# A new order for the head and the drain of a gathered mix and quantised FFN

## The edit

- Head: the matrix keys and the diagonal move from the table's transfer to the head of `key`; `key` comes in two parts, the second (for tiles 2 and 3) behind x of tile 0 and the gate's inverse vector. The two inverse vectors come apart, one from SP, one from ACT. SP waits for the gather and writes it out ahead of w_up and x of tile 3. POOL clears `mix_all` before it waits for the tokens.
- Head, PE: 28 warm-up products, 3 more behind the first and the second selection, no fill. Tile 0's first half is transposed before tile 2's mix, its second half after it; ACT's copies follow that order. DVE builds the fourth choice before the second placement.
- The low-bit checks go from DVE (two in the head, one in the sixth turn of its loop) to ACT, as copies with a summed output: one between the last two tiles' quantisations, two after the last copy. The flag is raised after the last addition.
- Groups are tiles 0-3, 4-7, 8-9 and 10-11.
- The last two down products write the two banks of `qt_ps` instead of `o_ps` and no longer wait for the drain of the tile before; ACT instead of DVE copies `qm_t` of these tiles. PE, DVE and ACT get a written-out order for the last turns, with 36 more warm products on PE among them.

```diff
-    WARM_UP = 24
+    WARM_UP = 28
-    GROUP = 4
-    GROUPS = 3
+    GROUPS = ((0, 4), (4, 8), (8, 10), (10, 12))
+        def o_bank(t):
+            if t < TILES - 2:
+                return o_ps[:, :]
+            return qt_ps[1 - t % 2][:, :, :, :].rearrange("p a c r -> p (a c r)").bitcast(F32)
...
-            sp.dma_start(key[:, :], keys).then_inc(key_in, 16)
+            sp.dma_start(key[:, 0:first_keys], keys[:, 0:first_keys]).then_inc(key_in, 16)
             load(0)
+            spread(inv_gate_in, inv_in[:, 0, :], 0, T)
+            sp.dma_start(key[:, first_keys:], keys[:, first_keys:]).then_inc(more_keys_in, 16)
             load(1)
             load(2)
             load_weight(0, w_gate)
+            sp.wait_ge(picked_in, 16)
+            sp.dma_start(picked_dram, picked[:, :]).then_inc(picked_out, 16)
             load_weight(1, w_up)
             load(3)
-            sp.wait_ge(picked_in, 16)
-            sp.dma_start(picked_dram, picked[:, :]).then_inc(picked_out, 16)
...
+            nc.gpsimd.memset(mix_all[:, EARLY:TILES, :], 0.0).then_inc(mix_zero, 1)
             pool.wait_ge(token_in, 16)
             pool.indirect_dma_start(picked[:, :], None, mix_w,
...
-            nc.gpsimd.memset(mix_all[:, EARLY:TILES, :], 0.0).then_inc(mix_zero, 1)
...
+            def last_qm_out(t):
+                act.wait_ge(qmt_done, t + 1)
+                act.wait_ge(down_done, t - 1)
+                nc.scalar.activation(qm_t[t % 2][:, :, :], qmt_ps[:, t % 2, 0:IC, :], ACT.Copy,
+                                     bias=-float(OFFSET)).then_inc(qmt_out, 1)
+
+            def rest_in(m):
+                act.wait_ge(w_in[m], 16)
+                if m > 0:
+                    act.wait_ge(rest_done, m)
+                nc.scalar.activation(q[0][:, :, :].rearrange("p a b -> p (a b)"), low_bits(raw[0][:, m, :]), ACT.Copy,
+                                     accum_out=rest_most[:, m:m + 1]).then_inc(rest_done, 1)
...
-            for i in range(TILES + 6):
+            y_out(0)
+            y_out(1)
+            quantise(0)
+            first_q_out(0)
+            y_out(2)
+            first_q_out(1)
+            for i in range(3, TILES + 3):
...
+            quantise_mid(TILES - 2)
+            last_qm_out(TILES - 2)
+            rest_in(0)
+            quantise_mid(TILES - 1)
+            last_qm_out(TILES - 1)
+            rest_in(1)
+            rest_in(2)
...
+            down_out(TILES - 5)
+            gate_up_out(TILES - 1)
+            amax_mid(TILES - 2)
+            qm_out(TILES - 3)
+            intermediate(TILES - 1)
+            scales(TILES + 1)
+            down_out(TILES - 4)
+            amax_mid(TILES - 1)
+            scales(TILES + 2)
+            down_out(TILES - 3)
+            down_out(TILES - 2)
+            down_out(TILES - 1)
...
-                if t >= 1:
+                if 1 <= t < TILES - 2:
                     pe.wait_ge(ffn_done, t)
-                down_products(t % 2, 1).then_inc(down_done, 1)
+                if t >= TILES - 2:
+                    pe.wait_ge(qt_out, TILES + 1)
+                down_products(t % 2, 1, o_bank(t)).then_inc(down_done, 1)
...
             keep_warm(WARM_UP)
             select(0)
+            keep_warm(3)
             mix_in_batch(0)
             select(1)
+            keep_warm(3)
             mix_in_batch(1)
             select(2)
             select(3)
-            keep_warm(FILL)
-            for i in range(2, TILES + 6):
+            first_transpose(0)
+            mix_in_batch(2)
+            first_transpose(1)
+            for i in range(3, TILES + 3):
...
+            keep_warm(FILL)
+            transpose_mid(TILES - 2)
+            down(TILES - 3)
+            keep_warm(FILL // 2)
+            down(TILES - 2)
+            keep_warm(FILL)
+            transpose_mid(TILES - 1)
+            keep_warm(FILL // 2)
+            down(TILES - 1)
+            add_rests()
```

More of the change, by code:

```diff
@@ L129, in adaln_ffn @@
         again_x = sem("again_x")
-        added = [sem(f"added{g}") for g in range(GROUPS)]
+        added = [sem(f"added{g}") for g in range(len(GROUPS))]
         group_stored = sem("group_stored")
@@ L197, in _ @@
                 load(t)
-            for g in range(GROUPS):
+            for g in range(len(GROUPS)):
                 store_group(g)
-            for t in range(GROUP * GROUPS, TILES):
+            for t in range(GROUPED, TILES):
                 store(t)
-            sp.wait_ge(group_stored, 16 * GROUPS)
+            sp.wait_ge(group_stored, 16 * len(GROUPS))
             for p in range(RES):
@@ L257, in _ @@
                     smooth_mid(i - 6)
-                if i - 9 >= 0 and (i - 9) % GROUP == GROUP - 1 and i - 9 < GROUP * GROUPS:
-                    add_group((i - 9) // GROUP)
-                if GROUP * GROUPS <= i - 9 < TILES - 1:
+                for g, (_, end) in enumerate(GROUPS):
+                    if i - 9 == end - 1:
+                        add_group(g)
+                if GROUPED <= i - 9 < TILES - 1:
                     residual(i - 9)
@@ L350, in _ @@
                     act.wait_ge(stored[p], 16)
-                act.wait_ge(group_stored, 16 * GROUPS)
-                for t in range(GROUP * GROUPS):
+                act.wait_ge(group_stored, 16 * len(GROUPS))
+                for t in range(GROUPED):
                     act.dma_start(x_sb[:, t * T:(t + 1) * T], x_rows[t * P:(t + 1) * P, :]).then_inc(again_x, 16)
@@ L510, in _ @@
             place(3)
-            rest_in(0)
             amax_in(1)
             scales(1)
-            rest_in(1)
-            for i in range(2, TILES + 6):
+            for i in range(2, TILES + 1):
                 if exists(i - 6):
@@ L591, in half_of_q, with first_transpose @@
                 return last
+            def first_transpose(m):
+                pe.wait_ge(ident_done, 1)
+                pe.wait_ge(q_done, m + 1)
+                half_of_q(0, m, m).then_inc(qt_done, 1)
             def transpose_q(t):
[L594 to L599, removed]
                 pe.wait_ge(q_done, 2 * (t + 1))
@@ L712, in laid_out @@
     row = np.arange(S * C)
-    states = np.zeros((P, S * C // P + per + S * C * C // P), dtype=np.float32)
     n = S * C // P
-    states[:, :n] = (row // C * 256 + row % C).reshape(n, P).T
-    states[:, n:n + per] = np.repeat(np.eye(per), C, axis=0)
-    states[:, n + per:] = mix.reshape(n, P, C).transpose(1, 0, 2).reshape(P, -1)
+    header = np.zeros((P, n + per), dtype=np.float32)
+    header[:, :n] = (row // C * 256 + row % C).reshape(n, P).T
+    header[:, n:] = np.repeat(np.eye(per), C, axis=0)
+    states = mix.reshape(n, P, C).transpose(1, 0, 2).reshape(P, -1)
+    keys = np.repeat(keys.view(np.uint16).reshape(1, -1), P, axis=0)
     def by_contraction(w):
```

108 lines of the change are left out of this document (53 added, 55 removed).

## The computation

```
y  = einsum('bct,bcd->bdt', x, weights[token]).astype(bfloat16)     # 2048 rows of 512
qg, sg = dynamic_quant(y, inv_gate); qu, su = dynamic_quant(y, inv_up)
gate = (qg @ w_gate.T) * sg * s_wgate; up = (qu @ w_up.T) * su * s_wup    # 256 columns
inter = clip(silu(gate) * up, -10, 10).astype(bfloat16)
qi, si = dynamic_quant(inter, inv_inter)
out = x + (qi @ w_down.T) * si * s_wdown
# dynamic_quant(a, inv): xs = a * inv; scale = max(max|xs| / 127, 1e-8) by row; q = clip(round(xs / scale))
```

## Baseline

| | |
|---|---|
| median of 3 runs | 95.34 us (94.69 to 96.09) |
| profiled execution | 96.17 us, of which the traced span is 94.4 us |
| busy, share of the span | PE 69%, DVE 74%, ACT 62%, POOL 64% |
| transfers | 15.32 MB, mean 162 GB/s |
| `picked` from issue to landing | 7.5 us |
| x, a tile, median | 4.5 us |

### Its profile

How to read it: one execution, slowest core, us unless ns; L and a number is a source line. 1 busy time by engine, 2 the same in 40 slices (tenths; PEclk the granted TensorE clock), 3 DMA queues, 4 the chain that set the end, 5 groups by cost and what they waited for, 6 DMA issues and landing times.

```text
span 94.4 us, 1451 instructions
## 1 busy us (share of the span) xinstructions
PE 64.8 (69%) x417; PEld 39.3 (42%) x422; DVE 69.4 (74%) x154; ACT 58.4 (62%) x98; POOL 60.0 (64%) x62
## 2 busy tenths in 40 slices
PE   5879799985759679777797797887946652354000
PEld 5766579462435445344364254344424431010000
DVE  0540757949658899999999999999999968755000
ACT  0502053098789999499999989999998864100000
POOL 2055435065868988849899999899993425955000
PEclk9999999999999999999999999999999999755555
DMA  1669948788940330312218995903983702982991
GB/s 41 179 214 410 312 152 172 167 200 213 352 137 16 111 87 28 111 16 99 61 57 212 184 160 216 343 0 63 219 170 148 297 0 56 219 174 82 374 387 56
DMA packets 8041, 15.32 MB, mean 162 GB/s; under 512 B 2272, under 2 KB 2656, under 8 KB 7648
## 3 DMA queue, kind: packets, MB, share of 16 engines
q1 hardware_dynamic: 7152, 11.21, 37.5%
q0 software_dynamic: 512, 3.41, 18.1%
q10 hardware_dynamic: 368, 0.59, 1.7%
HBM read 7.61 MB, written 4.46 MB: 128 GB/s over the span
## 4 chain that ended last, share of the span: by engine, by line
DMA 22%; ACT 18%; issue 17%; POOL 13%; PE 10%; DVE 9%; SPq 3%; ACTq 1%; POOLq 0%
DMA picked<-in_mix_w,tokens 8%; DMA x_sb<-in_x 6%; ACT q_t L293 6%; ACT q L280 5%; POOL xs L216 5%; DMA tokens<-in_token 5%; POOL xm L230 4%; DMA picked_dram<-picked 3%; PE y_ps L584 3%; PE o_ps L645 3%; ACT qm L305 3%; POOL clipped L221 3%; ACT y_bf L273 2%; PE gu_ps L608 2%; SPq L189 2%
## 5 line engine op out<-in xcount | busy, mean ns | idle before, releaser
L216 POOL TENSOR_TENSOR xs<-y_bf,inv_in 128x1024 f32<-128x1024 bf16 x15 | 32.8, 2184 | 10.1 <-ACT y_bf L273 10.1
L608 PE MATMUL gu_ps<-raw,q_t 128*128 128x256 bf16 x128 | 17.3, 276 | 10.5 <-ACT q_t L293 10.1
L280 ACT ACTIVATE q<-xs,rscale 128x512 f32<-128x512 f32 x32 | 21.5, 716 | 4.4 <-DVE rscale L412 2.3
L584 PE MATMUL y_ps<-x_sb,mix_all 128*128 128x512 f32 x32 | 19.5, 696 | 1.8 <-DVE mix_all L370 0.9
L608 PEld LDWEIGHTS gu_ps<-raw,q_t 128*128 128x128 bf16 x128 | 10.9, 96 | 19.2 <-ACT q_t L293 16.7
L395 DVE TENSOR_REDUCE y_ps<-xs 128x2 f32<-128x1024 f32 x15 | 18.3, 1218 | 0.0
L273 ACT ACTIVATE y_bf<-y_ps 128x512 bf16<-128x512 f32 x16 | 9.4, 585 | 12.7 <-PE y_ps L584 12.7
L293 ACT ACTIVATE q_t<-qt_ps 128x1024 bf16<-128x1024 f16 x15 | 15.2, 1013 | 0.6 <-PE qt_ps L589 0.6
L589 PEld LDWEIGHTS qt_ps<-ident_f,q 128*128 128x128 f16 x128 | 8.1, 101 | 12.7 <-ACT q L280 10.8
L418 DVE TENSOR_TENSOR gu<-gu_ps,s_in 128x512 f32<-128x512 f32 x16 | 10.9, 684 | 2.3 <-PE gu_ps L608 2.3
L589 PE MATMUL qt_ps<-ident_f,q 128*128 128x128 f16 x128 | 10.3, 226 | 2.1 <-ACT q L280 2.1
(11 more groups left out here) (41 smaller groups left out, 63.5 us busy)
## 6 DMA issues: line engine op xcount, KB each, us to landing
x_sb<-in_x SPq DMA_DIRECT2D x16, 256.0 KB, 4.5
x_sb<-sums POOLq DMA_DIRECT2D x3, 1024.0 KB, 7.6
out<-x_sb SPq DMA_DIRECT2D x3, 1024.0 KB, 4.4
out<-res SPq DMA_DIRECT2D x4, 256.0 KB, 4.9
inv_in<-in_vectors ACTq DMA_DIRECT2D x1, 512.0 KB, 7.8
raw<-in_w_gate SPq DMA_DIRECT2D x1, 512.0 KB, 9.6
raw<-in_w_up SPq DMA_DIRECT2D x1, 512.0 KB, 10.7
raw<-in_w_down SPq DMA_DIRECT2D x1, 512.0 KB, 3.8
```

The source lines that it names most:

```text
L216: nc.gpsimd.tensor_tensor(xs[t % 2][:, :, :], y_bf[t % 2][:, :].unsqueeze(1).to_broadcast([P, 2, T]), inv_in[:, :, :], ALU.mult).then_inc( ...
L280: nc.scalar.activation(q[t % 2][:, m, :], xs[t % 2][:, m, :], ACT.Copy, bias=ROUND_TO_F16, scale=rscale[:, t, m:m + 1]).then_inc(q_done, 1)
L584: nc.tensor.matmul(y_ps[t % 2][:, :], mix_all[:, t, :], x_sb[:, t * T:(t + 1) * T], start=True, stop=True).then_inc(y_done, 1)
L608: last = nc.tensor.matmul(gu_ps[p][:, m, :], q_t[p][:, m, c, :], bf16_top(raw[j][:, m, c * I:(c + 1) * I]), start=(j == 0 and c == 0), sto ...
```

## On the chip

The edit saved 4.5% of the run time.

The changed kernel takes 91.07 us (median of 4 runs, 91.01 to 91.34) against 95.54 us beside it, a ratio of 0.9545 (95% interval 0.9469 to 0.9621). Its profiled execution took 91.01 us with a span of 89.1 us, 5.3 us less than the span before.

A forecast was written before the change was run, and what follows sets the result against it. Bounds: transfers and compute about equally at the start, VectorE in the middle, 2 MB of late stores at the end. Gains 1.1 + 1.4 + 4.2 = 6.7 us from 95.34 gave 88.7; own range 87.2 to 90, wide 85.8 to 92.2.

The forecast's parts named there:

- (b): Drain gives only half: slow check or slow-clocked fills delay the last addition; gain 2.4 us, time 90.5 to 91; chance 0.18.
- (c): Head loses: tile 4's x lands at 27 or clock rises later; head -1, time 91 to 92.5; chance 0.10.
- Head: Start to tile 4's mix: work on tiles 0 to 3 ends earlier, if tile 4's x lands in time; 1.1 us.
- Middle: Steady tiles: moving the third low-bit check off VectorE removes its stall between copies of y; 1.36 us, taken as 1.4.
- Drain, compute: Last tiles: shorter down products without the bank wait end the last addition near 85.9 instead of 87.49 us.
- Drain, transfers: End of span: halved third group lets its last store go at 83.3, not 85.88; span ends 90.2, 4.2 us gained.
- (e): Drain stays bound by 2 MB of stores if first half's accumulation is held up; gain 2 to 3 us, chance 0.05.
- the landing 5 us after the issue: Sign in the drain: the last accumulating transfer lands 5 us after it is issued.
- the span's end within 4.5 us of the last addition: Sign at the end of the drain: the span ends at most 4.5 us after VectorE's last addition.
- the last step: Whole kernel: the summed 6.7 us is subtracted from the 95.34 us median, giving 88.7.
- (a): Head: clock rises early, halving selections and mixes up to tile 2; about 2.5 us more gain, 86.2; chance 0.13.
- (d): First steady tiles: without the fill products TensorE stays at 1.2 GHz; slower, 97.5 us and above; chance 0.04.

The follow-up runs named there:

- the shared bank: Changed kernel with the last two down products back on `o_ps`, waiting for the previous tile's drain: 89.99 and 90.54 us, the other two 92.09 and 93.48.
- groups of four: Changed kernel with groups of tiles 0-3, 4-7 and 8-11: 93.5 us in three of five executions, 97.78 and 99.09 in the other two.
- late_store: Changed kernel with SP storing the fourth group before the third: 91.05, 91.08 and 90.05 us in three executions, 91.80 in a fourth.

## Review

### Why the prediction was right, and where its gain was too high

The direction and the three stretches were right; the point of 88.7 us was 2.4 us too low. The 91.07 us lie above the forecast's own range (87.2 to 90) and inside the wide one only because that reached over rivals (b) and (c). By its own steps:

*Head, 1.1 us forecast, 0.8 measured.* The compute chain gained more than forecast: TensorE was ready for tile 4's mix 1.35 us earlier (24.82 to 23.47), not 0.9. The load landed at 24.4 instead of the 23 taken, within its bounds, and took the rest: TensorE idled 0.96 us. The early gather bought little, since w_up, x of tile 3, w_down and the broadcasts still stood ahead of that load.

*Middle, 1.4 forecast, 1.1 measured.* The stall went, but the interval in its place is 3.79 us, not 3.55. It comes after VectorE's first scaling of a down product into `sums` (34.98 us); that this is the cause is likely, but not shown.

*Drain, compute.* Forecast as 1.6 us earlier for the last addition, measured 2.1 (17.9 after the last copy of y, not 20.0). The check on ScalarE took 1.05 us and 0.19 for reading its sum, near the estimate of 1.16; the products took 0.6 us with the clock held. As the forecast had it, this did not set the end, which the shared bank and the groups of four showed. The Trainium skill (ScalarE: Activation LUTs, section Rules for kernel authors) would keep such a reduction on VectorE. Here the 1.24 us on ScalarE against 1.21 on VectorE are no loss, and what decided was that the move took the check out of VectorE's full stretch.

*Drain, transfers: the step that was mis-sized.* "Its first half is accumulated and stored before 82, beside compute", for nothing, and the second half "moves 2.6 us less", so 5.0 us from issue to landing. It took 6.3: the first half's store, issued at 76.6, ran on the same engines. With that store moved it took the 5.1, and the end came no earlier, so these 512 KB have to be written beside the accumulation or behind it; the forecast left them out. The forecast's 4.2 us for the drain became 3.3. The miss would have been larger but for a slip the other way: 512 KB and three tiles are 1.3 MB, which at the forecast's 385 GB/s flow from 83.3 until 86.7, not 87.4. From the store's issue to the end the forecast has 6.9 us, and 6.4 were measured.

Rival (e) had named this collision for the first half. It took place there too: that half's accumulation, issued at 69.8 beside the second group's store, took 6.8 us. Rival (b) gave nearly the time, 90.5 to 91, for other reasons. The Trainium skill (DMA: Bandwidth & Descriptors, section Anatomy of one DMA — SWDGE (gpsimd) path) has the fit that the forecast took, by which halving such a transfer is worth 1.2 us, as an estimate. Without a store beside it, the 7.7 us of late_store's 1 MB accumulations (median) became 5.1, which is 2.6 us, so the measurement bears out the larger saving.

Of the signs that the forecast gave, two failed with this step: the landing 5 us after the issue, and the span's end within 4.5 us of the last addition, which took 5.7. The store of the group was issued before the last addition by 0.04 us only.

*The total.* The three terms make 5.3 us on the span instead of 6.7. The rest of the miss is the last step: the difference was taken from an execution of 96.17 us and subtracted from a median of 95.34. The changed kernel's profiled execution lies at its median (91.01 and 91.07), so 0.8 us of the difference (96.17 less 95.34) were that of one execution of the kernel before.

*Rivals.* (a) happens, in some executions, and does not give the 2.5 us in this kernel's order of loads: with an early rise late_store took 90.05 us, 1.0 less than its next two, and groups of four 97.78, some 4 more. (c) did not happen: x of tile 4 landed at 24.4 and the clock rose at 19.4, 0.7 us earlier than before. So (d) did not either, though the fill was gone.

### What to carry to other kernels

A stage that is made faster hands its gain to the next transfer: look up which load the earlier consumer will wait for, and move it in the issuing queue together with the change. In a drain that is bound by transfers, count every byte that is still to be moved, and not only the landing of one transfer: groups smaller by 512 KB were worth 2.4 us here, an earlier landing of the last one nothing, and leaving the last accumulation out, for two more additions on GpSimd, 2.8 us. Subtract like from like: one profiled execution from another, or medians from medians.

### What was not expected of the hardware

The clock of TensorE can rise behind 28 warm-up products (at 4.5 to 5.1 us in four of the ten profiled executions that have them); behind 24 it rose near 20 us in all three that were profiled. In none of the four did it stay up: it fell at 11.4 us during the selections in two, and at 18.1 and 22.2 us in the others, the latter in the wait for x. The kernel with groups of four took 4 us more with it, the one with the moved store no more than without. The DMA engines were full at 197 to 201 GB/s where an accumulating transfer ran alone (80 to 82 us before, 84 to 86 us with groups of four) and at 380 where plain stores did. A load of the tokens, 0.2 KB, took 4.4 us before and 5.5 after, as long as large ones; in the second profile of the changed kernel it took 3.3.
